# Chunk attention beside sixteen experts: order of the small products, and the place of the gathered expert outputs on the last tile

### What does this kernel compute?

```python
def _L1_attn_ref(x, w_qkv, w_out, b_out):      # 16 heads of 64, CHUNK = 64
    q, k, v = jnp.split(jnp.einsum('bnd,ed->bne', x, w_qkv), 3, axis=-1)
    qb, kb, vb = (to_blocks(q), to_blocks(k), to_blocks(v))
    scores = jnp.einsum('bhgqd,bhgkd->bhgqk', qb, kb) * scale
    attn = jax.nn.softmax(scores, axis=-1)
    ob = jnp.einsum('bhgqk,bhgkd->bhgqd', attn, vb)
    ...
    return jnp.einsum('bne,de->bnd', out, w_out) + b_out

def _L1_ffn_ref(x, Wg, W1, b1, W11, b11, W2, b2, Ws1, bs1, Ws11, bs11, Ws2, bs2):
    # gates: softmax over the best K = 2 of E = 16 logits
    for e in range(E):
        h = jax.nn.silu(xf @ W1[e] + b1[e]) * (xf @ W11[e] + b11[e])
        y = y + (h @ W2[e] + b2[e]) * gates[:, e, None]
    z = jax.nn.silu(xf @ Ws1 + bs1) * (xf @ Ws11 + bs11) @ Ws2 + bs2
    return (y + z).reshape(b, t, d)

xn = _layernorm(x, axis=-1)
s = _L1_attn_ref(xn, ...)
g = _silu(_L1_ffn_ref(xn, ...))
x = x + s * g
```

### What was edited?

The loops of the score and value products go over the pairs outside and the two chunks inside. On the last tile VectorE adds the gathered outputs ahead of the division, TensorE turns the sums ahead of the turn of the attention's output, and VectorE adds them to `g` ahead of the copy of that output. Before, all three came behind the last tile. Counts and sizes of the instructions are the same.

```diff
@@ scores(i), and likewise weigh(i)
-                        for j in range(JW):
-                            for pair in range(PAIRS):
+                        for pair in range(PAIRS):
+                            for j in range(JW):
                                 for half in range(2):
@@ TensorE
                         for n in range(1, EACH - 1):
                             expert(i, n)
+                        if i == MT - 1:
+                            pe.wait_ge(E["kept"], BLOCKS)
+                            for t in range(NT):
+                                pe.wait_ge(E["y"], t + 1)
+                                for j in range(QT):
+                                    ins = pe.transpose(k.bank[:, 4 + t, P * j:P * j + P], y[:, QT * t + j, :], k.ident[:, :])
+                                ins.then_inc(E["yturned"], 1)
                         back(i)
                         expert(i, EACH - 1)
                         project(i)
-                    pe.wait_ge(E["kept"], BLOCKS)
-                    for t in range(NT):
-                        pe.wait_ge(E["y"], t + 1)
...
@@ VectorE
                         expert(i, 0)
+                        if i == MT - 1:
+                            for t in range(NT):
+                                collect(t)
                         divide(i)
                         for n in range(1, EACH - 1):
                             expert(i, n)
+                        if i == MT - 1:
+                            for t in range(NT):
+                                dve.wait_ge(E["yturned"], t + 1)
+                                dve.tensor_tensor(k.g[:, tok(t)], k.g[:, tok(t)], k.bank[:, 4 + t, :], ALU.add).then_inc(E["z"], 1)
                         copy_back(i)
                         keep_out(i)
-                    for t in range(NT):
-                        collect(t)
-                    for t in range(NT):
-                        dve.wait_ge(E["yturned"], t + 1)
-                        dve.tensor_tensor(...)
```

More of the change, by code:

```diff
@@ L1249, in _ @@
                         project(i)
-                    pe.wait_ge(E["kept"], BLOCKS)
-                    for t in range(NT):
-                        pe.wait_ge(E["y"], t + 1)
-                        for i in range(QT):
-                            ins = pe.transpose(k.bank[:, 4 + t, P * i:P * i + P], y[:, QT * t + i, :], k.ident[:, :])
-                        ins.then_inc(E["yturned"], 1)
                 @block.scalar
@@ L1403, in _ @@
                             expert(i, n)
+                        if i == MT - 1:
+                            for t in range(NT):
+                                dve.wait_ge(E["yturned"], t + 1)
+                                dve.tensor_tensor(k.g[:, tok(t)], k.g[:, tok(t)], k.bank[:, 4 + t, :], ALU.add).then_inc(E["z"], 1)
                         copy_back(i)
                         keep_out(i)
-                    for t in range(NT):
-                        collect(t)
-                    for t in range(NT):
-                        dve.wait_ge(E["yturned"], t + 1)
-                        dve.tensor_tensor(k.g[:, tok(t)], k.g[:, tok(t)], k.bank[:, 4 + t, :], ALU.add).then_inc(E["z"], 1)
 def split_values(dve, own, m, v):
```

### What did one profiled run look like?

How to read it: one execution, slowest core, us unless ns; L and a number is a source line. 1 busy time by engine, 2 the same in 40 slices (tenths; PEclk the granted TensorE clock), 3 DMA queues, 4 the chain that set the end, 5 groups by cost and what they waited for, 6 DMA issues and landing times. The chain is left out here.

```text
span 1522.4 us, 30344 instructions; the slowest of 8 cores (1489.0 to 1522.4 us)
## 1 busy us (share of the span) xinstructions
PE 1336.0 (88%) x12106; PEld 810.1 (53%) x12106; DVE 958.6 (63%) x1454; ACT 776.6 (51%) x1418; POOL 198.3 (13%) x199
## 2 busy tenths in 40 slices
PE   7999989956899999999998787797888888878887
PEld 3445459944465556556554334535536546446455
DVE  4835356634566656666665577487587677786784
ACT  3524346431566566556654363372565555644644
POOL 0000401230000000000000132040140230220300
PEclk9997999986999999999999787897999999999998
DMA  8002105412000000000003032041140140220300
GB/s 241 24 1 54 41 28 176 142 42 55 18 20 6 15 20 13 8 20 15 1 1 136 0 91 68 15 108 45 37 129 3 44 116 2 69 83 16 73 10 5
DMA packets 44684, 75.79 MB, mean 50 GB/s; under 512 B 9136, under 2 KB 30400, under 8 KB 43264
## 3 DMA queue, kind: packets, MB, share of 16 engines
q1 hardware_dynamic: 42320, 65.82, 15.5%
q0 software_dynamic: 2224, 8.03, 1.7%
HBM read 45.52 MB, written 5.24 MB: 33 GB/s over the span
## 5 line engine op out<-in xcount | busy, mean ns | idle before, releaser
L1790 ACT ACTIVATE l2a_p<-banks,l2a_top 128x1024 f32<-128x1024 f32 x128 | 142.8, 1115 | 132.6 <-DVE l2a_top L1735 132.6
L1735 DVE TENSOR_REDUCE l2a_top<-banks 128x1 f32<-128x1024 f32 x128 | 150.9, 1220 | 35.4 <-PE banks L1662 35.4
L1744 DVE COPY l2a_pt<-banks 128x512 f32<-128x512 f32 x128 | 88.6, 692 | 113.0 <-PE banks L1672 106.1
L1672 PE MATMUL banks<-ident,l2a_p 128*128 128x128 f32 x1024 | 138.1, 278 | 8.5 <-ACT l2a_pt L1781 4.2
L1672 PEld LDWEIGHTS banks<-ident,l2a_p 128*128 128x128 f32 x1024 | 110.7, 141 | 59.9 <-ACT l2a_p L1790 36.0
L1662 PE MATMUL banks<-l2a_k,l2a_q 64*128 64x512 f32 x512 | 128.9, 622 | 2.0 <-PEq L1594 2.0
L1686 PE MATMUL banks<-l2a_pt,l2a_v 128*64 128x256 f32 x1024 | 124.4, 385 | 0.0
L1686 PEld LDWEIGHTS banks<-l2a_pt,l2a_v 128*64 128x64 f32 x1024 | 68.0, 136 | 75.0 <-issue 47.2
L2552 PE MATMUL banks<-l3f_sh,l3f_wq 128*128 128x448 f32 (+6 forms) x192 | 82.1, 510 | 10.7 <-PEq L2720 8.1
L1781 ACT COPY l2a_pt<-banks 128x512 f32<-128x512 f32 x128 | 74.3, 580 | 15.4 <-PE banks L1672 15.4
L1827 POOL COPY l2a_wide<-l2a_sum 128x256 f32<-128x256 f32 x32 | 20.2, 630 | 450.4 <-DVE l2a_sum L1748 450.4
(11 more groups left out here) (407 smaller groups left out, 2626.6 us busy)
## 6 DMA issues: line engine op xcount, KB each, us to landing
moe_ew<-in_moe_experts SPq DMA_DIRECT2D x16, 386.0 KB, 4.7
l3f_wq<-in_l3f_wqk SPq DMA_DIRECT2D x6, 1024.0 KB, 5.0
l2a_q<-l2a_q SPq DMA_DIRECT2D x32, 128.0 KB, 2.3
l3f_rot<-l3f_straight SPq DMA_DIRECT2D x32, 112.0 KB, 2.3
l3f_rot<-l3f_straight SPq DMA_DIRECT2D x32, 104.0 KB, 2.2
l3f_wv<-in_l3f_wv SPq DMA_DIRECT2D x6, 512.0 KB, 5.6
l3f_wo<-in_l3f_wo SPq DMA_DIRECT2D x6, 512.0 KB, 4.0
l3f_rot<-l3f_straight SPq DMA_DIRECT2D x32, 96.0 KB, 2.2
```

What stands on the lines that cost most here:

```text
L1672: ins = pe.transpose(k.bank[:, 4 + half, P * c:P * c + P], p[:, u % 2, at:at + P], k.ident[:, :])
L1735: dve.tensor_reduce(top[:, u % 4:u % 4 + 1], two(2 * (u % 2)), AX.X, ALU.max, negate=True).then_inc(S["top"], 1)
L1744: dve.tensor_copy(pt[:, m % 2, h, 4:8, at:at + P], k.bank[:, 5, :].rearrange("p (a b) -> p a b", b=P)).then_inc(S["kept_b"], 1)
L1790: act.activation(p[:, u % 2, :], two(2 * (u % 2)), ACT.Exp, bias=top[:, u % 4:u % 4 + 1], accum_out=total[:, m % 2, i:i + 1]).then_inc(S[" ...
```

### How fast was the old version?

| what | us |
| --- | --- |
| time, median of 3 runs (1519.26 to 1529.15) | 1528.6 |
| the profiled execution's own time | 1524.22 |
| its span (core 3, the slowest; the others 1489.0 to 1514.9) | 1522.4 |
| TensorE, VectorE, ScalarE busy | 1336.0, 958.6, 776.6 |
| TensorE busy from 222 to 318 us on core 3 | 94.12 of 96.00 |
| value products of the last tile on core 3 | from 327.88 to about 342.2 |
| the 16 gathers on core 3: issued | from 317.35 to 335.56 |

### What was expected?

It took the small products as paced by weight loads (order: 0 us) and the slowest core's tail as waiting for the late value product (6 us less): 1528.6 - 6 = 1522.6, stated as 1522 us, range 1513 to 1531.

### Did it help?

Change in run time: -1.3%.

The kernel takes 1504.4 us where the one before takes 1520.6 (medians of 6 executions each; the first three of before had a median of 1528.6). Two of the six after, 1572.6 and 1597.3 us, are left out of the ratio, since their cores 4 to 7 ran at a lower granted clock (0.87 to 0.89) than the rest. The ratio is 0.987, 95% interval [0.9837, 0.9902]; the other four have a median of 1502.6, so the kernel takes 16 to 18 us less. Forecast were 6 us.

What follows compares the result with a forecast made beforehand.

Steps and rivals of the forecast that it cites:

- the new product order should buy nothing: Small products of the chunk attention: paced by weight loads, whose number and width stay, so the new order saves 0 us.
- twice as many parts of the array take turns: Window attention's 32-column loads, 14 ns apart against 27: half the columns, not the parts in turn, give half the time.
- The old rows: Profile rows before the change: 64 value-product records in 1.91 us, 27 ns apart; 93 window-attention records in 1.50 us, 14 ns apart.
- The tail: Last token tile, core 3: sums (4.53 us) fit into the 18.16 us wait for the value product; next stage 6 us earlier.
- The way to slower: Cores without the late product wait for gathers, next stage 6 us later; 1535 us if on the slowest; slower by over 1% 0.04.
- The start of the sum: Base time of the whole kernel before the change, 1528.6 us, from which the forecast subtracts 6 us.

### Why was the prediction wrong?

**Main cause.** The time fell by 16 to 18 us (from a median of 1520.6 to 1504.4, or to 1502.6 over the executions that the ratio compares; ratio 0.987 [0.9837, 0.9902]). The larger part of it, and the one that was not forecast, is the order of the small products. A group of 64 records takes 1.16 us where it took 1.91, 0.75 us less in each of 16 groups, and between the groups TensorE has no idle time to hide that (busy all but 0.6 of 82 us). With this order alone, the first part of the stage that runs chunk attention beside the experts, from its first score product to the end of the last, is 95.4 us and not 104.6. The second part, from there to the next stage, is shortened by the moved sums and turns: by 7.6 us on the four cores on which the last value product is held up. "Held up" means that, while the gathers run, TensorE gets that product's instructions one by one, so that it takes 13 to 17 us. The slowest core was one of these before and after, and on them the whole stage went from 148.7 to 132.4 us, 16.3 less (8.6 in the first part, 7.6 in the second), about as much as the time fell. In the later runs of the single parts the ratios of the times decide nothing; the shares rest on the lengths of the two parts in the traces, and on the lower quartile of the spans of cores 4 to 7, which fell by 9.9 us with the order alone, 9.4 with the moved work alone and 18.4 with both.

**The step that failed: "the new product order should buy nothing".** The sum had 0 us for the order; measured are 9.2 us. The prediction set 27 ns from start to start in products of 64x64 beside 14 ns in the window attention's products, with loads of 32 columns and eight parts of the array in turn. It read half the time as the effect of half the columns: pace set by the weight loads. It held that "twice as many parts of the array take turns" there and make no difference. But the old order visits only two of its four quarters in turn, the row halves of one column half, so there were four times as many. The runs show that the columns of a load do not set the pace: with the same loads of 64 columns, four quarters in turn give 15 ns a record and no longer 27. The old rows differed in two things at once, columns and parts in turn, and could not decide. With products that alternate between the column halves but stay in one row half, again two quarters in turn, the groups still took 1.91 us and the ratio was 1.0041 [0.9993, 1.0089], so it does not matter which half changes. One reading that fits the products of 64x64 is that a quarter is busy some 54 ns with a record: two in turn give 27, four 13.5, near the 15 measured. That is an estimate from these three rows. Eight parts at 14 ns show that it does not go on below that. Nor is it shown that the quarters do it and not the places of the results, of which as many take turns in every order that was run. The Trainium skill, page "TensorEngine Tiling (Array Packing)", section "Key Properties" under "Tiling Modes", says that different tiles can run their weight loads and products in parallel. The trace agrees: 1.91 us with two quarters in turn, 1.16 with four.

**The tail: right in its cause, and undersized by 1.6 us.** Forecast were 6 us less on the slowest core, from sums that fit into the wait for the held-up product. Measured are 7.6 us as the mean of such cores in the traces of before and after (44.0 to 36.4 us from the end of the last scores to the next stage), and again 36.4 with this part alone. On the slowest core of the kernel after, the second sum ended at 332.85 and the product's end released the division at 333.18. So the wait is just filled: on two of the four cores the sum, which waits for the last gathers, ended last.

**The way to slower: it happened, on the other cores.** The prediction feared that cores without the late product would wait for the gathers. They do: their second part grew by 6.5 us (30.0 to 36.5), where 6 were named, and 36.3 and 35.9 us were measured with the moved work alone. With the faster products these cores still gained 3.5 us over the stage (134.4 to 130.9). The slowest core was of the other kind when profiled, so this did not set its time; but the two kinds are now only 1.5 us apart in the stage, and either can hold the slowest core.

**The start of the sum.** The 1528.6 us were the median of three executions; six have 1520.6. From that base the 6 us would have led to 1514.6, still 10 to 12 us too high: that is about the product order's 9.2 and the 1.6 of the tail.

**Left over.** The profiled executions differ by 22.8 us in their slowest cores (1522.4 and 1499.6): 0.9 before the stage, 16.6 in it, 5.3 behind it. Behind it the cores of one kernel differ by more than that among each other (before, 1151.5 us on core 0 and 1164.0 on core 3), so nothing is put down to the change there.

### What carries over to other kernels?

With many small fp32 products of 64x64, each with its own weight load, order them so that all four quarters of the array (and the places of their results) take turns before one comes again: the loops that pick the quarter belong inside. The gain counts where TensorE has no idle time; here 9.2 of 10.5 us. Two rows that differ in two things do not tell which of them sets a pace: look for a third, or say that both laws fit and give the other its chance. Work moved ahead of a late product's successor is free only on cores that have the wait for that product: read the same place on every core before moving it. Here it cost the others 6.5 us.

### What did the runs show of the hardware?

- While the 16 indirect gathers run, TensorE gets the instructions of the last value product, after its first 32 to 43 records, one or a few at a time, 0.7 us and more apart, on the four cores of one die: 13 to 17 us for a product of 1.2 to 1.9 us. These were cores 0 to 3 in the trace of the kernel before and 4 to 7 in that of the kernel after, and 4 to 7 in the five later traces, of four kernels, in which gathers and product overlap. The gathers ran on the other four cores too, and there the product took 1.2 to 1.9 us. With the gathers held back until the product was done, it took 1.91 us on all eight cores. Why it is one die at a time, and by what path a gather slows TensorE, was not tried and is open.
- Small fp32 products with a load each took 27 ns a record with two quarters of 64x64 in turn, 15 with four, and 14 with eight parts of 64x32. Whether 14 is a floor, and which resource sets it, is not shown.
- Cores of one die can have different clocks: in one execution of the whole change cores 0, 1, 4 and 5 had a granted clock of 0.81 from 240 to 280 us and cores 2, 3, 6 and 7 had 1.00. The first part of the stage took 103 to 107 us on the former and 94 to 98 on the latter.
